# A transformer layer with FP4 activations: the order of the quantization passes in the feed-forward stage

## The edit

In the feed-forward stage `quant` is split: a chunk's `quant_deq` is emitted after the next chunk's product and `quant_pre`, and the scratch buffers become two. To make room, the tile of attention rows is one buffer instead of two, and is loaded one tile later, ahead of the down projection that it is added to. The scratch addresses are laid out anew.

```diff
+        F_XT = [fscr_base, fscr_base + 4096]
+        F_AT = fscr_base + 8192
+        F_HQT = fscr_base + 12288
+        F_HQ = F_HQT + 2 * NI * 128
+        F_U = [F_HQ + 2 * I, F_HQ + 2 * I + 2048]
+        F_M = [F_U[1] + 2048, F_U[1] + 4096]
+        F_QS = [F_M[1] + 2048, F_M[1] + 2560]
...
-            F_XT = [OT0, OT1]
-            F_AT = [RZBC, RZBC + 4096]
-            F_HQT = RZBC2
-            F_HQ = RZBC2 + 2 * NI * 128
-            F_U = F_HQ + 2 * I
-            F_QS = F_U + 4 * ICH
-            F_M = OT1 + 4096
...
-                    P.emit("sync", lambda e, at=at, row0=row0: e.dma_start(
-                        out=at, in_=attn_scr[row0:row0 + 128, :]),
-                        waits=[(s_sc, s_sc.n)]
-                              + ([(s_ws, ws_attn)] if t == 0 else
-                                 ([(s_po, po_f_slot[pp])] if po_f_slot[pp] else [])),
-                        inc=(s_sc, 16))
-                    at_ld = s_sc.n
+                    pend_deq = None
                     for ici in range(NICH):
...
                         hmul_ve[ip] = s_ve.n
-                        ve_q = quant(hbuf[:, i0:i0 + ilen], hq[:, i0:i0 + ilen],
-                                     F_U, F_M, F_QS, ilen, extra_ve_wait=tr_pe_done)
-                        hbuf_rd[ici] = ve_q
+                        tok = quant_pre(hbuf[:, i0:i0 + ilen], F_U[ip], F_M[ip],
+                                        F_QS[ip], ilen)
+                        if pend_deq is not None:
+                            pi0, pilen, ptok = pend_deq
+                            hbuf_rd[ici - 1] = quant_deq(
+                                ptok, hq[:, pi0:pi0 + pilen], pilen,
+                                extra_pe_wait=tr_pe_done)
+                        pend_deq = (i0, ilen, tok)
+                    pi0, pilen, ptok = pend_deq
+                    hbuf_rd[NICH - 1] = quant_deq(
+                        ptok, hq[:, pi0:pi0 + pilen], pilen, extra_pe_wait=tr_pe_done)
                     ve_hq = s_ve.n
                 if prev is not None:
-                    pxt, pat, px_ld, pat_ld, prow0 = prev
+                    pxt, px_ld, prow0 = prev
+                    pat = vf(F_AT, D)
+                    P.emit("sync", lambda e, pat=pat, prow0=prow0: e.dma_start(
+                        out=pat, in_=attn_scr[prow0:prow0 + 128, :]),
+                        waits=[(s_sc, s_sc.n)]
+                              + ([(s_ws, ws_attn)] if t == 1 else
+                                 ([(s_po, po_f_prev)] if po_f_prev else [])),
+                        inc=(s_sc, 16))
+                    pat_ld = s_sc.n
```

More of the change, by code:

```diff
@@ L132, in build_core_program @@
         SH1 = 4 * S + 4 * S + 6144 + 4096 + 4096
-        SH2 = 4 * 4 * D + 2 * NI * 128 + 2 * I + 4 * ICH * 2 + 768 + 6 * QC + 8 * S + 4096
         SH3 = 31744
@@ L139, in build_core_program @@
         else:
-            shared = alloc_extra(max(SH1, SH2, SH3))
+            shared = alloc_extra(33000)
             tail_base = fscr_base = ln_base = shared
@@ L154, in build_core_program @@
             WOT = alloc_extra(2 * NCD * D)
+        F_XT = [fscr_base, fscr_base + 4096]
[5 more added lines that the diff above has]
+        F_QS = [F_M[1] + 2048, F_M[1] + 2560]
+        assert F_QS[1] + 512 <= fscr_base + 33000, (F_QS,)
         L_X = [ln_base, ln_base + 4096]
@@ L163, in build_core_program @@
         STATS = [ln_base + 31488, ln_base + 31616]
-        if tail_base == 0 and fscr_base == 0:
-            F_XT = [OT0, OT1]
-            F_AT = [RZBC, RZBC + 4096]
-            F_HQT = RZBC2
-            F_HQ = RZBC2 + 2 * NI * 128
-            F_U = F_HQ + 2 * I
-            F_QS = F_U + 4 * ICH
-            F_M = OT1 + 4096
[L173 to L182, removed]
         wbase = F_WG
@@ L724, in build_core_program @@
             st_xt = [0, 0]
-            po_f_slot = [0, 0]
+            po_f_prev = 0
             tr_pe_done = 0
@@ L733, in build_core_program @@
                     row0 = b * S + t * 128
-                    xt, at = vf(F_XT[pp], D), vf(F_AT[pp], D)
+                    xt = vf(F_XT[pp], D)
                     P.emit("sync", lambda e, xt=xt, row0=row0: e.dma_start(
@@ L806, in build_core_program @@
                     po_f = s_po.n
-                    po_f_slot[(t - 1) % 2] = po_f
+                    po_f_prev = po_f
                     P.emit("sync", lambda e, pxt=pxt, prow0=prow0: e.dma_start(
@@ L828, in build_core_program @@
                     tr_pe_done = s_pe.n
-                    prev = (xt, at, x_ld, at_ld, row0)
+                    prev = (xt, x_ld, row0)
         P.wait("sync", [(s_st, s_st.n)])
```

## What the kernel has to compute

```python
def fp4_quant_dequant(x):          # blocks of 16 along the last dim
    xb = x.reshape(shape[:-1] + (shape[-1] // BLOCK, BLOCK))
    scale = jnp.max(jnp.abs(xb), axis=-1, keepdims=True) / 6.0
    scale = jnp.maximum(scale, jnp.float32(1e-12))
    xn = xb / scale
    idx = jnp.searchsorted(_MID, jnp.abs(xn))
    q = _GRID[idx] * jnp.sign(xn) * scale
    return q.reshape(shape)

def fp4_linear(x, w):
    return jnp.einsum('bsk,nk->bsn', fp4_quant_dequant(x), fp4_quant_dequant(w))

# x: (32, 2048, 1024) float32; 16 heads of 64; I = 2816
xn = _layernorm(x, axis=-1)
h = silu(fp4_linear(xn, w_gate)) * fp4_linear(xn, w_up)
return x + causal_attention(xn) + fp4_linear(h, w_down)
```

## Where the time went without the edit

| | before |
|---|---|
| time, median of 2 runs | 10129.08 us (10124.23 to 10133.92) |
| the profiled execution | 10063.77 us, span of its slowest core 10062.2 us |
| spans of the 8 cores | 10019.8 to 10062.2 us, granted TensorE clock 0.734 on each |
| TensorE matmuls busy | 5838.1 us (58% of the span) |
| VectorE busy | 2925.0 us (29%) |
| ScalarE busy | 2405.3 us (24%) |
| GpSimd busy | 2261.9 us (22%) |
| the chain that ended last, by engine | PE 31%, DVE 24%, POOL 18%, issue 9%, DMA 8%, ACT 7% |
| in 300 us of a feed-forward stage (3000 to 3300): busy | PE 199.82 us, DVE 131.52 us, POOL 84.86 us; clock 0.80 |

### Its profile

How to read it: one execution, slowest core, us unless ns; L and a number is a source line. 1 busy time by engine, 2 the same in 40 slices (tenths; PEclk the granted TensorE clock), 3 DMA queues, 4 the chain that set the end, 5 groups by cost and what they waited for, 6 DMA issues and landing times.

```text
span 10062.2 us, 80914 instructions; the slowest of 8 cores (10019.8 to 10062.2 us)
## 1 busy us (share of the span) xinstructions
PE 5838.1 (58%) x21136; PEld 2285.2 (23%) x21136; DVE 2925.0 (29%) x5204; ACT 2405.3 (24%) x4112; POOL 2261.9 (22%) x2257
## 2 busy tenths in 40 slices
PE   0000015886566637885666548884666468856666
PEld 0000002221233313221233213221333222212222
DVE  1232344001244452000344460011444430003443
ACT  0000013453111123552111134551111235531111
POOL 0222222112122221111222220112222211121222
PEclk9999987655777767556787767557877675558877
DMA  3111110001300010003100100004000100031000
GB/s 114 38 41 41 50 55 19 9 1 46 114 26 32 26 46 17 1 1 116 57 26 26 48 26 9 1 1 153 26 32 26 46 23 1 1 94 73 26 26 30
DMA packets 143215, 387.42 MB, mean 39 GB/s; under 512 B 78208, under 2 KB 79232, under 8 KB 134016
## 3 DMA queue, kind: packets, MB, share of 16 engines
q1 hardware_dynamic: 142784, 382.25, 11.8%
HBM read 288.36 MB, written 93.32 MB: 38 GB/s over the span
## 4 chain that ended last, share of the span: by engine, by line
PE 31%; DVE 24%; POOL 18%; issue 9%; DMA 8%; ACT 7%; DVEq 1%; SPq 1%; POOLq 1%; ACTq 0%
PE ps_c L604 8%; POOL heap L257 7%; POOL heap L259 7%; PE ps_a L578 5%; POOL heap L597 4%; DVE heap L247 4%; DVE heap L238 4%; DVE heap L269 4%; PE ps_b L578 3%; DVE heap L775 2%; DVE heap L253 2%; DVE heap L250 2%; PE ps_a L544 2%; PE ps_b L544 2%; PE ps_a L691 2%
## 5 line engine op out<-in xcount | busy, mean ns | idle before, releaser
L257 POOL TENSOR_TENSOR heap<-heap 128x512 f32<-128x512 f32 (+3 forms) x564 | 780.3, 1383 | 4852.4 <-DVE heap L253 4852.4
L604 PE MATMUL ps_c<-heap 128*65 128x512 bf16 (+3 forms) x2560 | 1174.4, 558 | 296.4 <-ACT heap L590 225.3
L597 POOL TENSOR_TENSOR heap<-heap,tri 128x128 bf16<-128x128 bf16 x1024 | 436.1, 426 | 2505.9 <-ACT heap L590 2396.2
L615 DVE CAST heap<-ps_c 64x512 bf16<-64x512 f32 x256 | 174.9, 683 | 2769.1 <-PE ps_c L604 2769.1
L269 DVE TENSOR_TENSOR heap<-heap 128x512 bf16<-128x512 f32 (+3 forms) x564 | 415.3, 736 | 1605.5 <-POOL heap L259 1605.5
L590 ACT ACTIVATE heap<-ps_a 128x512 bf16<-128x512 f32 (+1 forms) x1280 | 668.0, 573 | 603.4 <-PE ps_a L578 596.8
L259 POOL TENSOR_TENSOR heap<-heap 128x512 f32<-128x512 f32 (+3 forms) x564 | 764.1, 1355 | 82.3 <-POOL heap L257 2.2
L789 PE MATMUL ps_c<-heap 128*128 128x512 bf16 x2816 | 705.7, 416 | 5.0 <-ACT heap L823 5.0
L763 PE MATMUL ps_a<-heap 128*128 128x512 bf16 x1536 | 495.2, 480 | 275.3 <-DVE heap L775 275.3
L578 PE MATMUL ps_a<-heap 64*128 64x512 bf16 (+1 forms) x1280 | 630.8, 595 | 0.0
L323 PE MATMUL ps_t<-idn,heap 128*128 128x128 bf16 x352 | 44.5, 306 | 981.4 <-DVE heap L269 981.4
(11 more groups left out here) (73 smaller groups left out, 5994.4 us busy)
## 6 DMA issues: line engine op xcount, KB each, us to landing
heap<-x SPq DMA_DIRECT2D x128, 512.0 KB, 3.7
heap<-rz_d SPq DMA_DIRECT2D x64, 512.0 KB, 6.7
attn_scr<-heap SPq DMA_DIRECT2D x64, 512.0 KB, 2.6
heap<-attn_scr SPq DMA_DIRECT2D x64, 512.0 KB, 4.8
out<-heap SPq DMA_DIRECT2D x64, 512.0 KB, 2.6
heap<-wg_d SPq DMA_DIRECT2D x4, 5632.0 KB, 20.3
heap<-wu_d SPq DMA_DIRECT2D x4, 5632.0 KB, 35.8
heap<-wd_d SPq DMA_DIRECT2D x4, 5632.0 KB, 19.5
```

Of the source, the lines that this page charges most:

```text
L257: P.emit("gpsimd", lambda e: e.tensor_tensor(u, u, M, op=ALU.add), waits=[(s_ve, ve_m), (s_po, s_po.n)], inc=(s_po, 1))
L597: P.emit("gpsimd", lambda e, eb=eb: e.tensor_tensor(eb[:, 0:128], eb[:, 0:128], tri[:], op=ALU.mult), waits=[(s_ac, ac_exp), (s_po, s_po.n ...
L604: p_=p_, s_=s_, vst=vst, jm=jmax: e.matmul(pv[0:65, off:off + n], vst[:, j, p_ * 2 + s_, 0:65], eb[:, 0:n], start=(j == 0), stop=(j == jm ...
```

## Forecast, written ahead of the run

The prediction took the serial VectorE and GpSimd round in the feed-forward stage as the bound. A tile falling 12.8 us to 44.2, times 64, saves 820 us: 9300 us forecast, from 9080 to 9490.

## Measured

Run time went down by 8.0%.

| | before | after |
|---|---|---|
| time, median | 10092.55 us of 10 runs (10058.37 to 10133.92) | 9272.9 us of 11 runs (9244.15 to 9349.64) |
| ratio | | 0.9196, 95% interval 0.9167 to 0.9224 |
| the profiled execution's span | 10062.2 us | 9245.5 us |
| granted clock, by core | 0.734 | 0.745 to 0.747 |
| VectorE busy | 2925.0 us | 3135.9 us |

The kernel became 8% faster; the median fell by 820 us. Ratios are taken over the runs in the fast state alone, so they are not exactly the quotients of the medians; a twelfth run of the kernel after, 9324.3 us, is on record and not in its median. The instructions of VectorE and GpSimd are the same in number (5204 and 2257), yet both engines are busy for longer.

The account below looks back on a forecast made before the run.

Parts of the forecast that it names:

- The round of VectorE and GpSimd sets the pace, and not TensorE or DMA: Feed-forward stage: one serial round through VectorE and GpSimd, 7.92 us from product to product, paces it; a tile takes 57.0 us.
- The sum of a tile: Feed-forward tile after the change: 4.3 + 4 x 5.5 + 3.5 + 2.3 + 12.1 = 44.2 us, 12.8 less.
- About 5.0 us of its own work plus 0.5 for working at once: Feed-forward round after the change: VectorE's own 4.19 plus 0.80 us, GpSimd's 2.8 us hidden, plus 0.5 us contention.
- the price of the collision: Feed-forward round: 0.5 us for engines working at once, taken from the layer norm's scaling pass, 1.35 us against 0.69 undisturbed.
- TensorE would not become the limit: Feed-forward matmuls: TensorE needs about 3.5 us per chunk at its fast rate and stays ahead of the round.
- The rival: Feed-forward matmuls: TensorE stays slow, 132 matmuls take 60 us, a tile about 63, the kernel 10,500 us; held unlikely.
- The later load of the attention rows costs nothing: Attention rows in the feed-forward stage: the later load has most of a tile to arrive in, costing nothing.

## Afterwards

### Why the prediction was right

The main cause of the outcome is the order on VectorE: the next chunk's product and first quantization passes now run while GpSimd rounds the chunk before, where VectorE used to sit idle for 3.05 us of a round of 7.92. With nothing but the dequantization put back in its old place the kernel took 10084.48 us, 0.9986 times the kernel before; with the change it took 9272.9 us, a ratio of 0.9196.

- **The round of VectorE and GpSimd sets the pace, and not TensorE or DMA: right.** The old round of 7.92 us fell to 5.49 us, and a tile from 57.26 to 44.38 us on average; 64 times the 12.88 us is 824 us, beside 820 measured and 820 forecast. A kernel in which only the next product went ahead of the dequantization had a round of 7.14 us and took 9816.37 us: the wait shrank by just the 0.79 us of work that was laid over it.
- **The sum of a tile: right to 0.1 us in the tile read, 44.31 against 44.2.** From product to product the first chunk takes 4.19 us (forecast 4.3) and the four after it 22.32 together (forecast 22.0: the first of them 5.85, each of the others 5.49); the short chunk 3.43 us (3.5) up to the last but one dequantization; the two last dequantizations 2.73 us (2.3), as the last still waits 1.62 us for GpSimd; then 11.64 us to the next tile's first product (12.1). The terms were off by up to half a us, up and down, so that the sum came out to 0.1 us is partly luck. (The forecast put five passes of the next chunk ahead of the dequantization; there are six, and its 4.19 us hold all six.)
- **"About 5.0 us of its own work plus 0.5 for working at once": the sum was right by luck, as its two parts were each off by 0.2, in opposite directions.** With GpSimd's passes cut to 16 columns (the rounding of the other columns left out) the round was 4.79 us, so the collision costs 0.70 and VectorE's own work is less than 5.0. The missing 0.2 us lies in the dequantization, which does not wait for the pass in front of it on its own engine: it starts 0.34 us after that pass has started (3005.89 to 3006.23), where a product that does wait starts after 0.53 us:

```profile
2995.15 0.43 DVE L241 TENSOR_SCALAR heap<-heap 128x512 f32<-128x512 f32 x1
...
2995.68 0.69 DVE L757 TENSOR_TENSOR heap<-heap,ps_b 128x512 f32<-128x512 f32 x1
```

- **That the price of the collision could be read off the layer norm was right; the pass was another.** The forecast took it from the scaling pass there, 1.35 us for 0.69. Here, in the steady round, that pass comes after GpSimd has finished and keeps its 0.69 us. Held instead is the small pass that makes scales of the block maxima, 0.89 us where it took 0.18; it ends 0.04 us after GpSimd's second pass. The scaling pass is held only in the short chunk (1.03 us for 0.43). The layer norm of the kernel before already had all of it, the small pass at 0.60 us, the dequantization 0.35 us after the start of the pass in front of it, and GpSimd's pass at 1.52 us beside it:

```profile
3706.31 1.26 POOL L257 TENSOR_TENSOR heap<-heap 128x512 f32<-128x512 f32 x1 [11.38 <-DVE heap L253]
...
3707.01 0.60 DVE L241 TENSOR_SCALAR heap<-heap 128x32 f32<-128x32 f32 x1
...
3707.72 1.26 POOL L259 TENSOR_TENSOR heap<-heap 128x512 f32<-128x512 f32 x1
...
3710.16 0.43 DVE L253 TENSOR_SCALAR heap<-heap 128x512 f32<-128x512 f32 x1
...
3710.51 0.68 DVE L269 TENSOR_TENSOR heap<-heap 128x512 bf16<-128x512 f32 x1
...
3710.80 1.52 POOL L257 TENSOR_TENSOR heap<-heap 128x512 f32<-128x512 f32 x1 [1.81 <-DVE heap L253]
```

  In the collisions read in both kernels the held pass ends its undisturbed length less about 0.14 us after the end of the pass that held it: the small pass 0.04 us after (3707.61 and 3707.57; 0.18 alone), the scaling pass of the short chunk 0.29 (3020.72 and 3020.43; 0.43 alone), GpSimd's pass 1.13 after the dequantization (3712.32 and 3711.19; 1.26 alone). An estimate from this and the lengths before the change, made afterwards, counts from the start of a dequantization: GpSimd's first pass ends at 0.69 + 1.13 = 1.82 us, its second, which starts 0.15 later, at 3.23, and the small pass, due to run from 2.38 to 2.56 (3114.18 to 3116.56 in the kernel before), at 3.27. That is 0.71 us late, where 0.70 was measured. The Trainium skill, "SBUF — State Buffer", section "Who interferes with whom", says that a VectorE instruction in a two-port mode, which `tensor_scalar` can enter, contends with GpSimd, and that whoever issues first gets the shared pair of ports for the whole instruction while the other fully blocks. The Trainium skill says in the same section that a VectorE instruction with two inputs in SBUF contends with a GpSimd instruction that reads SBUF. The traces agree on which passes are held: the small pass (a `tensor_scalar`), the scaling pass (two inputs in SBUF) and GpSimd's first pass beside the dequantization (1.53 us in place of 1.26 in the steady round) are, while the reduction and the product with an input in PSUM keep their 0.69 us beside a running GpSimd.
- **TensorE would not become the limit: right.** The rival, with TensorE staying on its slow rate, was forecast at 10,500 us. Even that was too dear: eight matmuls were counted at 3.62 us, the length of their row, but the next eight began 3.41 us after them (3141.50 to 3144.91 in the kernel before), so that 132 take 56 us, a tile about 59, and the kernel, by this estimate, about 10,200 us. The granted clock rose instead, while the gaps shrank. The clock here is a share of the full 2.4 GHz, a mean over times at that level and times at 1.2 GHz. These are the stretches of 300 us from 2700 on in the kernels before, with only the product ahead, after, and with short GpSimd passes, in this order (columns: stretch, its length, then PE, PEld, DVE, ACT and POOL busy, PEclk, DMA share, GB/s):

```profile
2700.00:3000.00 300.00, 198.67 (x841) 90.22 (x839) 129.72 (x259) 32.16 (x47) 86.93 (x69) 0.78 0.07 27
```

```profile
2700.00:3000.00 300.00, 195.79 (x877) 93.25 (x891) 141.84 (x282) 32.45 (x48) 93.82 (x75) 0.79 0.07 27
```

```profile
2700.00:3000.00 300.00, 232.02 (x1074) 111.43 (x1094) 186.58 (x329) 41.78 (x60) 118.21 (x87) 0.84 0.10 37
```

```profile
2700.00:3000.00 300.00, 248.40 (x1210) 119.97 (x1209) 178.19 (x362) 47.39 (x68) 47.41 (x96) 0.88 0.12 43
```

  With only the product ahead the clock stood at 0.79, hardly above the 0.78 of before, while the tiles gave 244 us and the medians 270 (10086.49 less 9816.37): that gain does not come from the clock. In the steady round after the change no product waits for TensorE (no idle time stands before it), so the clock can be on the path only at a tile's end, where the first matmuls of a tile still run at the lower level (their weight loads come 0.43 us apart, 3029.96 to 3032.52, and 0.22 later). From the last dequantization's end to the next product it took 12.15 us before (mean of ten tiles, 11.12 to 12.53) and 11.62 after (thirteen tiles, 11.38 to 11.95), an estimate of 34 us over 64 tiles. That the clock made this difference is not shown: with short GpSimd passes it took 11.77 us at a clock of 0.88.
- **The later load of the attention rows costs nothing: right.** It stayed in the kernel with the order put back, which took the time of the kernel before. After the change itself, the load landed 4.5 us (median) after it was issued, and the addition that needs it waited for TensorE in 4 of the 64 tiles and for a load in none.

### What to carry to other kernels

Where one engine starts work on another and then waits for it in order, count what it could do meanwhile: here the gain was the length of the independent work laid over the wait, and hardly more than the wait (a wait of 3.05 us gave 3.13 with GpSimd's passes cut short, 7.92 to 4.79, and 2.43 with them whole), whatever the engines' shares of busy time are. Price the overlap from a stretch of the same trace in which the two engines already work at once, and look for the cost in busy times that grew, since the instructions held here showed no idle time. Look there at every pass that grew and not at one alone: the layer norm of the old trace also showed the small pass held. What remains serial (here the tile's end, 12.15 us before and 11.62 after, and the last chunk's wait, 1.97 and 1.62) can be read from the old trace and be carried over almost unchanged.

### What was not expected of the hardware

The pass that was held was the shortest of the round: 32 numbers per partition, 0.18 us alone, 0.89 us in the steady round and 1.23 us in a tile's second chunk, where it waited for the rest of a GpSimd pass of 1.26 us. That it is held could be seen in the kernel before, in the layer norm (0.60 us). In the other direction, a GpSimd pass of 0.22 us over 16 columns took 0.47 us when it met VectorE's dequantization of 0.68 us. And VectorE and GpSimd got busier by 210.9 and 80.6 us with the same number of instructions: part of the busy time after the change is waiting.
